# Gate biases spread once and copied into the gates' banks by ScalarE, with the norms' engines swapped and a new order of work

## The edit

- The gate biases are spread over all rows once: `spread_gate_bias` on TensorE in the opening, into a bank of pair `b`, and `keep_gate_bias` on ScalarE, into the SBUF tile `gate_bias`.
- `seed(p, k)` on ScalarE copies them from there into gate bank `k`, behind the waits that `gate_state` had; `gate_state` waits for the seed and only adds. For `k == 0` the copy takes 256 columns, and a bias matmul of 256 columns without `start` adds the rest. Start flags of `weigh_nodes`, `distances` and `conv_odd` change so that a bank's `start` comes once.
- The norms of layers 0 to 2 swap engines: ScalarE scales graph 0, VectorE graph 1, and the shift is prepared with graph 0.
- `invert_sums` works by graph and no longer by pair.
- The warm-up comes in groups of 4, 3 and 3, with the first nodes of layer 0 ahead of the third; GpSimd makes the constants first.
- All five orders are new, except that of the loads.

```diff
@@ -117,6 +115,7 @@
         bias_parts = sb("bias_parts", [P, SUMMED_ROWS, P], F32R)
         ident = sb("ident", [P, P])
         self_diag = sb("self_diag", [P, P])
+        gate_bias = sb("gate_bias", [P, 4 * P])
         part_rows = sb("part_rows", [P, P], F32R)
         first_row = sb("first_row", [P, P], BF16)
...
@@ -365,13 +364,13 @@
                 pool.wait_ge(sem(f"stats{n}"), count)
                 pool.tensor_scalar(p.var_eps[:, n, at], p.stats[:, n, at, 1], EPS, None, ALU.add)\
                     .then_inc(sem(f"var{n}"), 1)
-                if g == 1:
+                if g == 0:
                     pool.tensor_scalar(p.minus_mean[:, n, :], p.stats[:, n, at, 0], -1.0, None, ALU.mult)\
                         .then_inc(sem(f"minus_mean{n}"), 1)
                 pool.wait_ge(sem(f"var{n}"), count)
                 pool.tensor_tensor(p.rstd[:, n, at], p.var_eps[:, n, at], minus_half[:, 0:tiles], ALU.pow)\
                     .then_inc(sem(f"rstd{n}"), 1)
-                if g == 1:
+                if g == 0:
                     pool.wait_ge(sem(f"minus_mean{n}"), p.n)
                     pool.wait_ge(sem(f"rstd{n}"), count)
                     pool.tensor_tensor(p.shift[:, n, :], p.minus_mean[:, n, :], p.rstd[:, n, at], ALU.mult)\
@@ -399,49 +398,49 @@
                 pool.tensor_tensor(first, first, second, ALU.mult).then_inc(sem("features"), 1)
 
 
+            constants()
             ones(a)
-            constants()
             bias_rows()
             layer_parameters()
+            add_self(a, 0)
             zero_edges(a)
-            add_self(a, 0)
             add_self(a, 1)
...
@@ -504,18 +503,18 @@
             def scaled(n, p, dst, z, name):
 
                 act.wait_ge(sem(f"shift{n}"), p.n)
-                for i in range(tiles, blocks):
-                    act.activation(dst[:, i, :], block_of(z, i - tiles), ACT.Identity, bias=p.shift[:, n, i - tiles:i - tiles + 1],
+                for i in range(tiles):
+                    act.activation(dst[:, i, :], block_of(z, i), ACT.Identity, bias=p.shift[:, n, i:i + 1],
                                    scale=p.rstd[:, n, i:i + 1]).then_inc(sem(name), 1)
 
             def norm0(p):
-                scaled(0, p, p.x1, p.z0[:, graph(1)], "x1_g1")
+                scaled(0, p, p.x1, p.z0[:, graph(0)], "x1_g0")
 
             def norm1(p):
-                scaled(1, p, p.x2, p.y1(1), "x2_g1")
+                scaled(1, p, p.x2, p.y1(0), "x2_g0")
 
             def norm2(p):
-                scaled(2, p, p.x3, p.y2(1), "x3_g1")
+                scaled(2, p, p.x3, p.y2(0), "x3_g0")
 
             def high_x3(p):
                 act.wait_ge(sem("x3t_ps"), p.n)
@@ -568,6 +567,26 @@
 
                 act.wait_ge(sem("xc_pre"), p.n)
                 act.activation(p.xch[:, :], p.xc_pre, ACT.Relu, bias=bn_shift[:, 1:2]).then_inc(sem("xc_high"), 1)
+
+            def keep_gate_bias():
+                act.wait_ge(sem("gate_bias_ps"), 1)
+                act.activation(gate_bias[:, :], b.bank[:, 2, :], ACT.Copy).then_inc(sem("gate_bias"), 1)
+
+            def seed(p, k):
+
+
+                if k == 0:
+                    act.wait_ge(sem("xc_base"), p.n)
+                elif k == 1:
+                    act.wait_ge(sem("near"), 2 * p.k + 2)
+                elif k == 2:
+                    act.wait_ge(sem("xc_pre"), p.n)
+                else:
+                    act.wait_ge(sem("nm_parts"), p.n)
+                if p.k == 0:
+                    act.wait_ge(sem("gate_bias"), 1)
+                cols = slice(0, 2 * P if k == 0 else 4 * P)
+                act.activation(p.gate_bank(k)[:, cols], gate_bias[:, cols], ACT.Copy).then_inc(sem(f"seed{k}"), 1)
 
             def gate_tanh(p, lo, hi):
...
@@ -595,94 +614,103 @@
             copy_u0(a, 0)
             positive_part(a, 0)
             copy_u0(a, 1)
+            keep_gate_bias()
             positive_part(a, 1)
             copy_u0(b, 0)
+            norm0(a)
+            copy_u0(b, 1)
             positive_part(b, 0)
-            copy_u0(b, 1)
             copy_u1(a, 0)
             positive_part(b, 1)
-            norm0(a)
+            copy_u1(a, 1)
             hidden(a, 0)
-            copy_u1(a, 1)
             hidden(a, 1)
             norm0(b)
             copy_u1(b, 0)
+            high_weights(0)
             copy_u1(b, 1)
-            high_weights(0)
+            norm1(a)
             hidden(b, 0)
+            copy_x2t(a, 0)
             hidden(b, 1)
-            norm1(a)
-            copy_x2t(a, 0)
-            high_weights(1)
             copy_x2t(a, 1)
             copy_q(a, 0)
+            high_weights(1)
             high_weights(2)
-            high_weights(3)
-            high_weights(4)
             copy_q(a, 1)
             norm1(b)
+            high_weights(3)
+            negate_max(a, 0)
             copy_x2t(b, 0)
-            negate_max(a, 0)
-            copy_x2t(b, 1)
-            copy_q(b, 0)
             exponentials(a, 0)
             exponentials(a, 1)
+            copy_q(b, 0)
+            copy_x2t(b, 1)
             negate_max(a, 1)
-            copy_q(b, 1)
             exponentials(a, 2)
             exponentials(a, 3)
             copy_expo_t(a, 0)
-            high_weights(5)
             copy_expo_t(a, 1)
             negate_max(b, 0)
             exponentials(b, 0)
+            copy_q(b, 1)
+            exponentials(b, 1)
+            high_weights(4)
+            copy_expo_t(b, 0)
+            high_weights(5)
+            high_weights(6)
+            norm2(a)
             negate_max(b, 1)
-            high_weights(6)
-            exponentials(b, 1)
             exponentials(b, 2)
             exponentials(b, 3)
-            copy_expo_t(b, 0)
+            high_x3(a)
+            copy_expo_t(b, 1)
             high_weights(7)
-            copy_expo_t(b, 1)
-            norm2(a)
-            high_weights(8)
-            high_x3(a)
             copy_x3t(a)
             hidden_conv(a)
-            norm2(b)
+            high_weights(8)
             features(a, "right0")
             high_weights(9)
+            features(a, "right1")
+            features(a, "left0")
+            high_weights(10)
+            norm2(b)
+            high_features(a, "right")
+            features(a, "left1")
             high_x3(b)
-            features(a, "right1")
+            high_features(a, "left")
             relu_msg(a)
-            features(a, "left0")
-            features(a, "left1")
-            high_features(a, "right")
             hidden_conv(b)
             copy_x3t(b)
-            high_features(a, "left")
+            nearness(a, 0)
+            high_weights(11)
             features(b, "right0")
-            high_weights(10)
+            nearness(a, 1)
             features(b, "right1")
+            relu_msg(b)
             features(b, "left0")
-            high_weights(11)
             features(b, "left1")
-            relu_msg(b)
-            nearness(a, 0)
-            nearness(a, 1)
+            high_weights(12)
+            seed(a, 0)
+            seed(a, 1)
+            seed(a, 2)
             high_features(b, "right")
-            high_weights(12)
+            high_xc(a)
+            high_features(b, "left")
             high_nm(a)
-            high_features(b, "left")
-            high_xc(a)
+            gate_tanh(a, 0, 2)
+            new_state(a, 0, 2)
             nearness(b, 0)
-            gate_tanh(a, 0, 2)
             nearness(b, 1)
-            new_state(a, 0, 2)
+            seed(b, 1)
+            seed(a, 3)
+            high_xc(b)
             high_nm(b)
-            high_xc(b)
+            seed(b, 0)
             gate_tanh(a, 2, 4)
             new_state(a, 2, 4)
+            seed(b, 3)
+            seed(b, 2)
             gate_tanh(b, 0, 2)
             gate_tanh(b, 2, 3)
             new_state(b, 0, 2)
@@ -750,9 +778,9 @@
 
             def normalize(n, p, dst, z, name):
 
-                dve.wait_ge(sem(f"rstd{n}"), 2 * p.k + 1)
-                for i in range(tiles):
-                    dve.tensor_scalar(dst[:, i, :], block_of(z, i), p.stats[:, n, i, 0:1], p.rstd[:, n, i:i + 1],
+                dve.wait_ge(sem(f"rstd{n}"), 2 * p.n)
+                for i in range(tiles, blocks):
+                    dve.tensor_scalar(dst[:, i, :], block_of(z, i - tiles), p.stats[:, n, i, 0:1], p.rstd[:, n, i:i + 1],
                                       ALU.subtract, ALU.mult).then_inc(sem(name), 1)
 
             def scaled_part(p, g):
...
@@ -799,13 +827,13 @@
                                                   op0=ALU.mult, op1=ALU.max, accum_out=p.row_max[:, k:k + 1])
                 op.then_inc(sem("prob"), 1)
 
-            def invert_sums(p):
-                dve.wait_ge(sem("expo"), blocks * p.n)
-                dve.reciprocal(p.row_inv[:, :], p.row_sum[:, :]).then_inc(sem("row_inv"), 1)
+            def invert_sums(p, g):
+                at = graph_tiles(g)
+                dve.wait_ge(sem("expo"), blocks * p.k + tiles * (g + 1))
```

(254 more changed lines are left out.)

## The program it belongs to

```python
x = norm(x + prelu(adj @ (x @ W) + bias))                                  # layer 0
x = norm(x + relu(((1 + eps) * x + adj @ x) @ W1 + b1) @ W2 + b2)          # layer 1
x = norm(x + softmax(where(key_mask, ((x @ W) @ x.T) * adj, -1e30)) @ x)   # layer 2
# layer 3
xc     = x.T
h      = relu(bn1(conv1d(xc, conv1_w, 1 tap)))
x_conv = relu(bn2(conv1d(h, conv2_w, 17 taps)) + xc).T
s      = x @ w_se.T + b_se
A      = exp(-squared_distances(s))
x_nmp  = (A * adj) @ relu(x @ w_msg.T + b_msg)
gi     = concat(x_conv, x_nmp) @ w_ih.T + b_ih       # r, z, n: 3 x 128 wide
gh     = x @ w_hh.T + b_hh
r, z   = sigmoid(gi_r + gh_r), sigmoid(gi_z + gh_z)
n      = tanh(gi_n + r * gh_n)
x      = norm(x + (1 - z) * n + z * x)
```

## Baseline

| what | value |
|---|---|
| median of 3 runs | 96.85 us (96.7 to 97.0) |
| profiled execution, its own time | 97.15 us |
| its span (first to last instruction) on the slowest core | 95.3 us |
| spans of the cores | 94.0 to 95.3 us |
| TensorE busy | 82.1 us (86%) |
| VectorE busy | 69.9 us (73%) |
| ScalarE busy | 48.5 us (51%) |
| GpSimd busy | 51.0 us (54%) |
| chain that ended last, by engine | PE 63%, DVE 14%, POOL 11%, ACT 5% |

### Profiler output for the unedited kernel

How to read it: one execution, slowest core, us unless ns; L and a number is a source line. 1 busy time by engine, 2 the same in 40 slices (tenths; PEclk the granted TensorE clock), 3 DMA queues, 4 the chain that set the end, 5 groups by cost and what they waited for, 6 DMA issues and landing times.

```text
span 95.3 us, 1555 instructions; the slowest of 8 cores (94.0 to 95.3 us)
## 1 busy us (share of the span) xinstructions
PE 82.1 (86%) x522; PEld 74.1 (78%) x522; DVE 69.9 (73%) x198; ACT 48.5 (51%) x116; POOL 51.0 (54%) x93
## 2 busy tenths in 40 slices
PE   0998898799999899797999999999999999997000
PEld 0996688599887589384999999989999999996000
DVE  0810489979668896978769999797704998898990
ACT  4001335735897899966599994516105106224100
POOL 6996266898498998788948299040000040020250
PEclk9999999999999999999999999999999999999955
DMA  3699999940000000000000000000000001001003
GB/s 64 164 275 332 252 329 324 357 179 27 0 3 0 3 0 0 0 7 0 0 0 0 0 0 7 0 0 0 0 0 0 7 0 55 0 3 55 0 0 110
DMA packets 2460, 6.08 MB, mean 64 GB/s; under 512 B 274, under 2 KB 1042, under 8 KB 2324
## 3 DMA queue, kind: packets, MB, share of 16 engines
q1 hardware_dynamic: 2448, 5.98, 19.7%
q10 hardware_dynamic: 4, 0.01, 0.1%
HBM read 5.46 MB, written 0.52 MB: 63 GB/s over the span
## 4 chain that ended last, share of the span: by engine, by line
PE 63%; DVE 14%; POOL 11%; ACT 5%; issue 3%; POOLq 1%; DVEq 0%
PE bank L1262 20%; PE bank L1302 13%; PE bank L1106 5%; POOL rstd L372 4%; PE bank L1098 4%; PE bank L1084 3%; PE bank L1112 3%; DVE bn L744 3%; PE bank L1238 2%; PE bank L1192 2%; ACT room L508 2%; PE bank L1127 1%; DVE weights L729 1%; DVE stats L748 1%; POOL w_raw L391 1%
## 5 line engine op out<-in xcount | busy, mean ns | idle before, releaser
L383 POOL TENSOR_TENSOR rstd<-var_eps,minus_half 128x2 f32<-128x2 f32 (+1 forms) x5 | 3.7, 742 | 25.6 <-DVE var_eps L948 25.6
L358 POOL TENSOR_TENSOR w_lo<-w_raw,w_hi 128x384 fp32r<-128x384 f32 (+1 forms) x13 | 13.2, 1022 | 5.3 <-ACT w_hi L591 5.3
L1262 PE MATMUL bank<-conv_h,w_hi 128*128 128x256 f32 x52 | 15.1, 291 | 0.0
L1262 PE MATMUL bank<-conv_h,w_lo 128*128 128x256 f32 x52 | 14.7, 283 | 0.0
L1262 PE MATMUL bank<-conv_l,w_hi 128*128 128x256 f32 x52 | 14.7, 283 | 0.0
L1262 PEld LDWEIGHTS bank<-conv_h,w_hi 128*128 128x128 f32 x52 | 9.8, 188 | 0.2
L1262 PEld LDWEIGHTS bank<-conv_h,w_lo 128*128 128x128 f32 x52 | 9.8, 189 | 0.1
L1262 PEld LDWEIGHTS bank<-conv_l,w_hi 128*128 128x128 f32 x52 | 9.8, 189 | 0.0
L372 POOL TENSOR_TENSOR rstd<-var_eps,minus_half 128x2 f32<-128x2 f32 x12 | 9.0, 752 | 0.5
L1084 PE MATMUL bank<-bias_parts,part_rows 128*128 128x512 f32 (+1 forms) x18 | 7.5, 428 | 0.0
L575 ACT ACTIVATE room<-bank 128x512 f32<-128x512 f32 (+1 forms) x5 | 2.6, 511 | 8.8 <-PE bank L1302 8.8
(11 more groups left out here) (146 smaller groups left out, 253.8 us busy)
## 6 DMA issues: line engine op xcount, KB each, us to landing
x_adjt<-in_x_adj_t SPq DMA_DIRECT2D x4, 384.0 KB, 6.9
w_raw<-in_w_split SPq DMA_DIRECT2D x1, 1280.0 KB, 14.1
adj<-in_adj SPq DMA_DIRECT2D x2, 512.0 KB, 12.7
w_raw<-in_w_split SPq DMA_DIRECT2D x1, 576.0 KB, 15.7
mask<-in_mask SPq DMA_DIRECT2D x2, 256.0 KB, 11.8
out_x<-room SPq DMA_DIRECT2D x3, 128.0 KB, 1.8
w_all<-in_w_full SPq DMA_DIRECT2D x1, 320.0 KB, 8.2
out_x<-room SPq DMA_DIRECT2D x2, 64.0 KB, 1.8
```

The lines of the kernel that those rows point to most:

```text
L358: pool.tensor_tensor(w_lo[:, lo * P:hi * P], w_raw[:, lo * P:hi * P], w_hi[:, lo * P:hi * P].bitcast(F32), ALU.subtract).then_inc(sem("w_p ...
L383: pool.tensor_tensor(p.rstd[:, 3, lo:hi], p.var_eps[:, 3, lo:hi], minus_half[:, 0:hi - lo], ALU.pow)\
L1262: op = pe.matmul(out.rearrange("p (g n) -> p g n", g=2), block_of(wp, w), part[which][:, :, k:k + half], start=(at == 0 and n == 0), stop= ...
```

## A guess before measuring

TensorE, its order fixed by hand, was taken to bound the kernel from about 44 to 88 us. 1.6 - 0.2 + 0.7 + 0.1 = 2.2 us less gave 94.7 us, forecast as 94.9 us, 8 times in 10 between 93.6 and 96.7 us.

## Measured

Change in run time: -3.2%.

The kernel after takes 93.9 us (median of 4 runs, 93.19 to 94.25) where the kernel before took 96.78 us in the same comparison: ratio 0.9684, 95% interval 0.9661 to 0.9707, so some 3.1 us less (2.9 us by the two medians). Times and ratios leave out a kernel's slower executions (one die longer at a lower granted clock, or over 1.5% above the fastest); the stage times with the gates' part out, and with the opening alone put into the kernel before, are from such ones. The profiled execution spans 91.8 us on its slowest core (91.0 to 91.8 us over the cores). TensorE is busy for 79.6 us (82.1 before), ScalarE for 53.2 us (48.5 before).

What follows compares the result with a forecast made beforehand.

Steps and rivals of the forecast that it cites:

- Gate biases: Gates' and convolutions' stretch: bias matmuls leaving TensorE save 1.6 us; ScalarE's copies, some 4.5 us, cost 0.2 us of stalls.
- the first half of the way in which the prediction had the change fail: ScalarE, in order, waits at a seed, holding up work behind; both halves cost over 2 us: 97.6 us; slower 0.10.
- The opening: Ahead of the first nodes: the bias matmul of 0.21 us no longer stands before them, 0.1 us less.
- the other half of the way in which the prediction had the change fail: Pause between warm-up and first nodes leaves first matmuls at lower clock; both halves cost over 2 us: 97.6 us; slower 0.10.
- Norms and order: Middle, ahead of 44 us: minus mean and shift leave the norms' chain, pair b's attention fills the wait; 0.7 us less.
- The tail: Behind the gates and convolutions: some 7.6 us on VectorE, ScalarE and GpSimd, left alone but for its order.

## Afterwards

### Why the prediction was right, and which of its steps were not

The prediction was 94.9 us in a range of 93.6 to 96.7 us; 93.9 us was measured, and the ratio is 0.9684. The gain has three parts, each measured, as ratios to before: the new opening (constants first, the first nodes ahead of the last warm-up matmuls and of the biases), 1.2 us when it alone is taken back; the gate biases off TensorE, 1.1 us when they alone are taken back; and the new orders together with the norms' swap, 0.6 us by themselves. With opening and gates both taken back the kernel took 96.24 us, by the ratios 2.5 us more than after, so the parts add up within 0.2 us. The time came out inside the range although the largest part, the opening, had been counted at 0.1 us: with 1.2 us for it the prediction's own sum of 94.7 us would have been 93.6 us, the lower end of its range. The width of the range carried that, which is luck and not insight.

**Gate biases: right in place, a little large in time.** The prediction took 1.6 us of columns off the stretch that TensorE fills, less 0.2 us of stalls, so 1.4 us. Between the first matmul of conv1 and the last of the gates, the kernel after takes 43.21 us, and 44.58 us with opening and gates' part taken out of it, where the opening alone doesn't change this stage (43.20 us): 1.4 us. By time it was 1.1 us. Stalls hardly show in the kernel after: TensorE waits for a seed once, its weight load for 0.2 us. ScalarE's eight copies take 4.1 us in all, for which the prediction had 4.5 us.

**But the part doesn't pay by itself, which the sum didn't see.** The same seeds in the old orders made the kernel before 1.1 us slower (97.97 us). The first seed waited 1.42 us in ScalarE's queue for a value of VectorE, with a piece of the gates' weights behind it, and TensorE was idle for 1.69 us for that piece's low part, and later for 0.52 us for a seed itself. With the piece ahead of the seeds it was 97.24 us, 0.5 us over before, with pair b's features behind a seed instead (0.57 us) and the other 0.52 us as they were. That is the first half of the way in which the prediction had the change fail (a seed holds up what stands behind it). What keeps it off in the kernel after is the order. VectorE makes the value that the first seed waits for at 51.7 us and not at 61.5 us, the last weights' piece is copied at 58.6 us, and the first two seeds run at once behind it. VectorE's row with the seeds alone in the old orders, the same row after, and ScalarE after, on core 2:

```profile
61.50 0.75 DVE L912 SCALAR_TENSOR_TENSOR room<-bank,bn_scale,room 128x512 f32<-128x512 f32 x1
...
51.71 0.74 DVE L910 SCALAR_TENSOR_TENSOR room<-bank,bn_scale,room 128x512 f32<-128x512 f32 x1
...
58.57 0.54 ACT L610 ACTIVATE w_hi<-w_raw 128x384 fp32r<-128x384 f32 x1
58.99 0.92 ACT L589 ACTIVATE bank<-gate_bias 128x256 f32<-128x256 f32 x2
60.82 0.60 ACT L589 ACTIVATE bank<-gate_bias 128x512 f32<-128x512 f32 x1 [0.91 <-DVE room L917]
```

There is a wait here too, 0.91 us at the third seed, and TensorE doesn't feel it: it has convolution work of pair b to do.

**The opening: the term that failed.** The prediction counted the one bias matmul that went behind the first nodes, 0.1 us. Measured were 1.2 us, with the opening put back alone (95.03 us), and 0.9 us with it alone in the kernel before (ratio 0.9908). It took the chain's 4.63 us of warm-up for given. In fact the data of the first graph lay ready while TensorE warmed up: in the kernel after its nodes run at 4.7 us without a wait for them. On core 0, before and then after (start us, us, engine, line, operation, count):

```profile
2.45 4.63 PE L1106 MATMUL bank<-ident 128*128 128x128 f32 x20 [2.45 <-POOL ident L293]
...
7.09 1.06 PE L1112 MATMUL bank<-x_adjt 128*128 128x256 f32 x4
...
9.23 1.03 PE L1112 MATMUL bank<-x_adjt 128*128 128x256 f32 x4
```

```profile
1.55 3.36 PE L1137 MATMUL bank<-ident 128*128 128x128 f32 x14 [1.55 <-POOL ident L292]
4.70 1.91 PE L1151 MATMUL bank<-x_adjt 128*128 128x256 f32 x4
...
6.62 0.83 PE L1137 MATMUL bank<-ident 128*128 128x128 f32 x6
...
7.74 1.03 PE L1151 MATMUL bank<-x_adjt 128*128 128x256 f32 x4
```

The constants ahead of the ones give 0.9 us (2.45 to 1.55 us), three warm-up matmuls fewer ahead of the nodes 1.3 us (4.63 to 3.36 us), and the bias behind them 0.2 us, the one term that the prediction had. That is the trace's split of the earlier start; no run took the three apart. The first nodes start 2.4 us earlier, but take 1.91 us for 1.06 us, and three warm-up matmuls follow in the wait for the copy. Nodes at half speed were the other half of the way in which the prediction had the change fail; they cost 0.85 us on core 0, without the pause that it put ahead of them, and the earlier start is worth more. (The 97.6 us that it gave for that way lie 2.9 us above its own sum, where it named only "over 2 us".) The second graph's nodes start 1.5 us earlier, now behind their load on the slowest core (0.91 us of wait on it). Layer 1 starts 1.1 us earlier by the median core, and nothing behind it gives that back: with the opening put back the later stages were the same to 0.01 us. The same held with the opening alone in the kernel before (later stages as before within 0.03 us). So in this kernel, whose engines wait on one another all the way, a lead in the opening is worth its full size at the end.

**Norms and order: right size by luck, wrong reason.** The prediction had 0.7 us, by taking minus mean and shift (0.4 us) off a norm's chain and by filling its wait with work of pair b. From layer 1 to conv1 the time fell from 29.08 to 27.03 us. Of that 0.89 us is attention's last part moved behind conv1, so 1.2 us is gain; the orders give 0.3 us back in the tail and 0.4 us in the opening (layer 1 starts at 14.55 us with them and the old opening, at 14.18 us before), while the gates' stretch gains 0.2 us (44.58 us against 43.93 and 0.89 us). That leaves 0.8 us by stages and 0.6 us by time.

The shorter chain doesn't explain it. In layer 2's norm of pair a the first graph's minus mean and shift left ScalarE's step but not the chain: the second graph's statistics are ready at 37.4 us, and GpSimd takes them up at 37.80 us, behind the first graph's shift. From those statistics to the end of the norm it takes 2.2 us (core 2), and 2.5 us before (core 4). Nor was the idle time what the prediction took it for: of the 0.75 us that it read from 40 to 45 us, 0.69 us was the wait ahead of conv1 for ScalarE's high part of x3, which stood behind a piece of the gates' weights (0.41 us) as well as behind the norm; it is 0.25 us after.

And the swap alone, with its neighbours moved, made the kernel before 5 to 6 us slower (101.6 and 103.05 us), while the kernel after without the swap took 100.9 us, 7 us more. Either half alone puts ScalarE's norm where it isn't ready or is wanted sooner; ScalarE then waited 10.4 us for shifts in the second of these runs and 0.7 us in the kernel after. Swap and orders are one part, and no run here splits its 0.6 us; the new orders with the old engines and ScalarE's norms moved to where their shifts are ready were not tried.

**The tail: said to stay, but 0.3 us longer.** From the last gate matmul to the end it took 7.57 us before and 7.89 us after, and 7.86 to 7.89 us in every kernel with the new orders, 7.53 to 7.57 us in every one with the old. In VectorE's timeline after, pair b's mix stands between the two steps of the last tile that the last tanh waits for; before, it ran ahead of them, in VectorE's wait (two rows of before, then three of after):

```profile
87.29 0.42 DVE L933 TENSOR_TENSOR room<-room 128x256 f32<-128x256 f32 x1
88.15 0.29 DVE L905 SCALAR_TENSOR_TENSOR room<-room,bank 128x128 f32<-128x128 f32 x1 [0.44 <-ACT room L575]
...
84.37 0.29 DVE L933 SCALAR_TENSOR_TENSOR room<-room,bank 128x128 f32<-128x128 f32 x1 [0.39 <-ACT room L594]
84.57 0.42 DVE L961 TENSOR_TENSOR room<-room 128x256 f32<-128x256 f32 x1
84.91 0.28 DVE L939 SCALAR_TENSOR_TENSOR room<-room,bank 128x128 f32<-128x128 f32 x1
```

VectorE works without a pause from the first of these steps to the last norm in both kernels, for 3.52 us before and 3.85 us after, and the mix, 0.34 us from start to start, is what that stretch has more. A run with it moved back wasn't made, so what it would give at the end is not shown.

### What to carry to other kernels

Work taken off a full engine is worth its time only if the engine that takes it over can do it without a wait in front of something else: before a copy goes into an in-order queue, look at what stands behind it there and who wants that. When an early chain begins with warm-up or set-up work, compare the moment when the first data lies ready with the moment when they are used; in this kernel what was won there (1.1 us at layer 1) reached the end undiminished. And a change of which engine does a step can't be judged in an order made for the other engine: here the swap in the old orders cost 5 to 6 us, the kernel after lost 7 us without the swap, and together swap and orders gained 0.6 us.

### What the runs showed of the hardware

The first nodes after the shorter warm-up ran at about half speed (1.91 us for 1.06 us, core 0) although the granted clock reads 1.00 from the start of the span; the warm-up matmuls themselves took 0.24 us for one record of 128 columns at first (3.36 us for 14) and 0.14 us later (0.83 us for 6). In the kernel before, the first nodes at 7.09 us still took 1.50 to 1.80 us on four of the eight cores and 1.03 to 1.09 us on the others. A factor of about two in the durations fits the clock's two levels; the granted clock in the rows doesn't show this early stretch.

Two gaps of 0.69 and 0.84 us around conv1, in the kernel with all three parts in the old orders, were followed on three of eight cores by a granted clock of 0.50 (on core 4 0.72 from 47.63 to 50 us and 0.50 from 50 to 52 us), though TensorE was without a pause again, and those cores took 1.1 us longer in that stage than the other five, which had the same gaps and a granted clock of 1.00. A short wait can thus cost more than itself, but need not. That activity releases TensorE's clock from 1.2 to 2.4 GHz is what the Trainium skill, "TensorE: Matmul & The Clock Gate", Part 1, says; the rows agree with its two levels.
